# The last three normalisations: the mean taken off by ScalarE, scale and residual sum fused on VectorE

**Profile.** The page is one execution under the profiler, slowest core; times in us unless marked ns, Lnnn a source line. Parts: engine busy times, 40 slices in busy tenths (PEclk is TensorE's granted clock), DMA queues, the critical chain, the costliest instruction groups (busy, mean ns, idle before and its releaser), DMA issues.

```text
span 418.9 us, 9551 instructions
## 1 busy us (share of the span) xinstructions
PE 397.9 (95%) x3443; PEld 301.6 (72%) x3443; DVE 274.7 (66%) x644; ACT 207.1 (49%) x381; POOL 122.9 (29%) x179
## 2 busy tenths in 40 slices
PE   8998999999999999898989999999999999999992
PEld 8775557676767766575768999999995444489991
DVE  5565677987879777877674694222225898736786
ACT  2745748586776757556551113444447766411110
POOL 2424514335152525303402002211222220015651
PEclk9999999999999999999999999999999999999998
DMA  8735235373634636360146750011111111114532
GB/s 259 220 109 151 64 84 189 92 228 89 217 90 123 193 87 211 101 196 1 55 140 204 246 189 27 27 50 52 52 50 39 52 40 39 40 47 120 152 113 75
DMA packets 50772, 47.29 MB, mean 113 GB/s; under 512 B 5350, under 2 KB 45542, under 8 KB 50726
## 3 DMA queue, kind: packets, MB, share of 16 engines
q1 hardware_dynamic: 44795, 38.31, 30.7%
q0 software_dynamic: 1632, 4.46, 3.7%
q10 hardware_dynamic: 4299, 3.92, 2.8%
HBM read 25.19 MB, written 8.65 MB: 81 GB/s over the span
## 4 chain that ended last, share of the span: by engine, by line
PE 81%; DVE 9%; issue 3%; ACT 3%; POOL 2%; DVEq 0%; ACTq 0%; POOLq 0%
PE bank L1420 41%; PE bank L1752 7%; PE bank L1424 6%; PE bank L1597 6%; PE bank L1617 5%; PE bank L1558 4%; PE bank L1777 3%; DVE nmax L1087 2%; PE bank L1496 2%; PE bank L1544 2%; PE bank L1433 2%; PE bank L1486 1%; DVE wall L1117 1%; DVE stats_at L991 1%; POOL rstd_at L644 1%
## 5 line engine op out<-in xcount | busy, mean ns | idle before, releaser
L1087 DVE TENSOR_REDUCE nmax<-bank 128x2 f32<-128x512 f32 x112 | 74.3, 686 | 27.3 <-PE bank L1558 26.7
L1420 PEld LDWEIGHTS bank<-stacks,wall 128*128 128x128 f32 x512 | 59.8, 192 | 2.5 <-issue 1.9
L1420 PE MATMUL bank<-stacks,wall 128*128 128x128 f32 x512 | 61.2, 276 | 0.4 <-ACT stacks L909 0.4
L1293 DVE TENSOR_TENSOR stacks<-stacks,bank 128x512 f32<-128x512 f32 x34 | 23.3, 687 | 53.3 <-PE bank L1420 50.8
L873 ACT ACTIVATE pv<-bank 128x512 f32<-128x512 f32 x64 | 38.2, 603 | 34.1 <-PE bank L1617 33.2
L909 ACT ACTIVATE stacks<-bank 128x512 f32<-128x512 f32 x34 | 20.3, 597 | 64.2 <-PE bank L1420 49.6
L873 ACT ACTIVATE wall<-bank 128x512 f32<-128x512 f32 x64 | 38.3, 606 | 24.9 <-PE bank L1617 24.8
L1617 PE MATMUL bank<-stacks 99*128 99x256 bf16 x256 | 48.8, 274 | 1.4 <-ACT wall L873 0.9
L1420 PE MATMUL bank<-wall,stacks 128*128 128x256 f32 (+1 forms) x208 | 49.2, 380 | 0.0
L1558 PE MATMUL bank<-stacks 96*128 96x256 bf16 x224 | 42.3, 273 | 4.8 <-DVE nmax L1087 4.7
L716 POOL DMA_INDIRECT stacks<-x_sc,row_i x18 | 20.3, 1125 | 89.2 <-PE bank L1424 70.1
(11 more groups left out here) (212 smaller groups left out, 795.0 us busy)
## 6 DMA issues: line engine op xcount, KB each, us to landing
stacks<-low_sb SPq DMA_DIRECT2D x144, 64.0 KB, 2.0
wall<-gate_up SPq DMA_DIRECT2D x8, 1024.0 KB, 5.5
wall<-down SPq DMA_DIRECT2D x8, 512.0 KB, 6.6
y_exp<-stacks ACTq DMA_DIRECT2D x18, 128.0 KB, 1.7
x_tok<-wall SPq DMA_DIRECT2D x8, 256.0 KB, 2.5
stacks<-x_tok SPq DMA_DIRECT2D x16, 128.0 KB
out<-stacks SPq DMA_DIRECT2D x8, 256.0 KB, 2.4
stacks<-low_sb SPq DMA_DIRECT2D x12, 128.0 KB, 2.4
```

What stands on the lines that cost most here:

```text
L1087: dve.tensor_reduce(nmax[:, half, qt, 2 * pair:2 * pair + 2], two(sm_bank[u % 2]), AX.X, ALU.max, negate=True).then_inc(sm["sm_max"], 1)
L1293: dve.tensor_tensor(to, sg, fu[:, :], ALU.mult).then_inc(sm["h_sb"], 1)
L1420: last = pe.matmul(out_ap, lhsT, rhs, start=(n == 0), stop=(n == len(pairs) - 1))
```

**Starting point.**

| what | before |
|---|---|
| median of 3 runs | 421.07 us (421.01 to 421.08) |
| profiled execution | 420.75 us |
| its span | 418.9 us |
| PE busy | 397.9 us (95%) |
| DVE busy | 274.7 us (66%) |
| ACT busy | 207.1 us (49%) |
| POOL busy | 122.9 us (29%) |
| last two PE slices of 40 | 9, 2 tenths |

**Computes.**

```python
x = x + _layernorm(attention(_layernorm(x)))
x = x + _layernorm(experts(_layernorm(x)))

def _layernorm(x, axis=-1, eps=1e-05):
    m = jnp.mean(x, axis=axis, keepdims=True)
    v = jnp.var(x, axis=axis, keepdims=True)
    return (x - m) / jnp.sqrt(v + eps)

# experts: top-1 of 8 routed, plus one shared, which all tokens pass
routed = einsum(up * silu(gate), down_proj)      # of the tokens of each expert
out = silu(x @ shared_gate_w) * (x @ shared_up_w) @ shared_down_w + routed.sum(axis=0)
```

**Change tried.** For the last three pairs VectorE also writes the negated mean (`less_mean`). ScalarE adds it to z in place, one activation a tile, and signals `centred`. VectorE then multiplies by the power and adds the input in one operation a tile. Pairs 0 to 4 stay as they are. Two semaphores are new.

```diff
+        minus_m = ffn[:, 4136:4140].rearrange("p (n g) -> p n g", n=2)
...
         @block.scalar
             run_ffn(act, body)
+            for c in (HALF - 3, HALF - 2, HALF - 1):
+                act.wait_ge(sm["minus_ready"], c - HALF + 4)
+                for g in range(2):
+                    z = z_of(c, c % 2)[:, g, :]
+                    act.activation(z, z, ACT.Identity, bias=minus_m[:, c % 2, g:g + 1]).then_inc(sm["centred"], 1)
...
             def last_part(c):
                 ...
                 dve.tensor_scalar(var_f[:, p, :], mv_f[:, p, :, 1], EPS, None, ALU.add
                                   ).then_inc(sm["out_var"], 1)
+                less_mean(c)
...
+            def less_mean(c):
+
+                dve.tensor_scalar(minus_m[:, c % 2, :], mv_f[:, c % 2, :, 0], -1.0, None, ALU.mult
+                                  ).then_inc(sm["minus_ready"], 1)
 
             def last_out(c):
-                normalise(c, c % 2)
-                plus_x(c)
+                dve.wait_ge(sm["out_rstd"], c + 1)
+                dve.wait_ge(sm["centred"], 2 * (c - HALF + 4))
+                for g in range(2):
+                    z = z_of(c, c % 2)[:, g, :]
+                    dve.scalar_tensor_tensor(z, z, rstd_f[:, c % 2, g:g + 1], x_sb[:, c + HALF * g, :], ALU.mult, ALU.add
+                                             ).then_inc(sm["fin_last" if c >= HALF - 2 else "fin_ready"], 1)
 
             def final(c, n, p):
                 ...
+                if c == HALF - 3:
+                    less_mean(c)
 
             def between_last():
-                normalise(HALF - 3, 1)
-                plus_x(HALF - 3)
+                last_out(HALF - 3)
                 first_part(HALF - 1)
```

More of the change, by code:

```diff
@@ L307, in program @@
             xl_in0 xl_in1 xT_ps xT_sb g_ps u_ps sg_sb h_sb hT_ps hT_sb w_first w_second gate_dve gate_act up_dve up_act down_dve y_ps ys_sb y_out0 y_out1
-            gathered0 gathered1 gathered2 gathered3 gathered4 gathered5 gathered6 gathered7 z_ready zn_ready fin_ready fin_last out_done0 out_done1""".split()
+            gathered0 gathered1 gathered2 gathered3 gathered4 gathered5 gathered6 gathered7 z_ready zn_ready fin_ready fin_last minus_ready centred out_done0 out_done1""".split()
         sm = {n: sem(n) for n in names}
@@ L1369, in plus_x @@
                     dve.tensor_tensor(z_of(c, c % 2)[:, g, :], z_of(c, c % 2)[:, g, :], x_sb[:, c + HALF * g, :], ALU.add
-                                      ).then_inc(sm["fin_last" if c >= HALF - 2 else "fin_ready"], 1)
+                                      ).then_inc(sm["fin_ready"], 1)
+            def less_mean(c):
+                dve.tensor_scalar(minus_m[:, c % 2, :], mv_f[:, c % 2, :, 0], -1.0, None, ALU.mult
+                                  ).then_inc(sm["minus_ready"], 1)
             def last_out(c):
-                normalise(c, c % 2)
-                plus_x(c)
+                dve.wait_ge(sm["out_rstd"], c + 1)
[4 more added lines that the diff above has]
+                                             ).then_inc(sm["fin_last" if c >= HALF - 2 else "fin_ready"], 1)
             def final(c, n, p):
```

**Predicted.** After TensorE's last products at 411.04 us VectorE alone was to set the kernel's end. 3 x 0.57 - 2 x 0.1 - 0.2 is 1.3 us, stores may cost 0.1: 1.2 us less, 419.85 us, between 419.3 and 420.4.

**Effect.** The edit hardly moved the run time (-0.35%).

The changed kernel takes 419.62 us (median of 10 runs, 419.15 to 420.69) against 421.07 us of the kernel before (10 runs, 420.45 to 421.53): a ratio of 0.9965, 95% interval 0.9955 to 0.9975, some 1.45 us less (1.05 to 1.9 by the interval). The profiled execution took 420.22 us, its span is 418.4 us; that one lies 0.6 us above the median of the changed kernel, and the profiled one of before (420.75 us) 0.3 us under its own, so that the two spans differ by 0.5 us only.

A forecast was written before the change was run, and what follows sets the result against it.

The forecast's parts named there:

- Each of the three pairs: End of kernel: all three last pairs save on VectorE; the last pair's start moves 0.4 us to 411.5, behind TensorE's 411.04.
- the forecasts with and without that pair's share: Third pair from last old: 420.3 us with its share, 419.6 without; it alone new: ratio 0.9985 with, 1.000 without.
- The saving of a pair: VectorE, last three pairs: four operations of some 1.45 us become two fused ones of about 0.88, saving about 0.57 us each.
- The negated mean: New small VectorE operation: 0.17 us alone, about 0.1 in a row, counted for the last two pairs only.
- The wait of the last pair: Before the last fused operations: VectorE done near 413.95, ScalarE near 414.1; with the signals VectorE waits about 0.2 us.
- The last two stores: At the kernel's end: the two last stores come closer together, which may cost 0.1 us.
- The way to a slower kernel: ScalarE loads another table, 1.28 us, and activations from SBUF take 0.65 us each: 421.2 us; chance of slower 0.03.

**Why the prediction was right, and where its terms were off.**

**The main cause of the gain.** In the end stage VectorE works almost without a gap and sets the end of the kernel, and ScalarE, idle there, took over a part of its work. The stage, from the start of TensorE's last products to the end of VectorE's last operation, went from 8.85 to 7.38 us, by 1.47 us; the medians went from 421.07 to 419.62. With the fusion kept and the subtraction given back to VectorE the stage took 9.08 us: without ScalarE nothing is left of the gain. That kernel took 421.42 us, with a ratio of 0.9992 (0.9979 to 1.0006) to the kernel before, which leaves room for 0.9 us at most. The fused form is thought to be needed all the same, as the shape that leaves VectorE one operation a tile when the mean is already off; no run took the mean off on ScalarE and left scale and addition apart.

**Each of the three pairs counts on VectorE's path.** The prediction summed all three, on the grounds that VectorE would still come to the last pair behind TensorE's last product, by some 0.46 us. So it was, by 0.29 us (TensorE ends at 412.01, VectorE's addition for the last pair starts at 412.30): with only the third pair from last put back in the old form the stage took 8.05 us, and with only that pair in the new form 8.19 us, so that it is worth 0.67 and 0.66 us. The times of these two kernels have intervals of about 0.13% to each side, hold the forecasts with and without that pair's share, and lean to those without it. But the times also hold the opening of the kernel, whose length differs by up to 1.5 us between executions (one early group of TensorE's products starts between 22.15 and 23.69 us, and from there to the last group all take 385.20 to 385.25 us); the stage, with its fixed start, does not, and it gives the pair its share.

**The saving of a pair was forecast too small.** The prediction took 0.57 us, from 1.45 less 0.88; it measured 0.65 us. The 1.45 runs from start to start, and 0.88 to the end of the second fused operation. The next operation starts 0.79 us behind the first one, before that end. Three pairs make that 0.24 us.

**The negated mean** was taken as 0.1 us in each of the last two pairs and costs 0.07 and 0.08. For the third pair from last it was to vanish in a wait for TensorE, and it did: VectorE's product for the last tile starts 0.28 us behind the start of TensorE's last group before and after. There was no room for more: ahead of that product a wait of 0.22 us is recorded before, and none after.

**The wait of the last pair was forecast with one holder only, and too short.** This is the step that missed. The prediction said that VectorE, done with the fused operations of the pair before, would wait about 0.2 us for ScalarE alone. Counted like that, from the end of those operations at 414.62 us to the start of the last ones at 414.89, the wait is 0.27 us; counted from 414.54, where VectorE could have gone on, it is 0.35 us. And the variance to the power of -0.5, which GpSimd works out and by which the last operations multiply, holds them as well as ScalarE: ScalarE's work ends at 413.88 + 0.91 = 414.79, the power at 413.85 + 0.93 = 414.78. With ScalarE's work for the last pair left out the stage shortened by 0.07 us only; with the need for the power gone too, by 0.34 us. The power had taken 0.79 us there before and takes 0.93 now, and the prediction had not reckoned with it at all.

**The last two stores** were given 0.1 us for coming closer together. The span ends 2.63 us behind VectorE's end before and after, so they cost nothing that shows.

Together: 3 x 0.65 - 0.15 - 0.35 is 1.45 us, where 3 x 0.57 - 2 x 0.1 - 0.2 - 0.1 made 1.2. The saving, the negated mean and the stores were off by 0.24, 0.05 and 0.1 us to one side, the wait by 0.15 to the other. Of this 0.15, 0.08 had to cancel: the saving of the last pair but one and the wait behind it were both counted from the same end of an operation, and what the one lacks the other lacks too. The other 0.07 cancelled by luck. 419.62 us lies 0.23 under the forecast 419.85, inside its range; with an interval of 1.05 to 1.9 us the times alone could not tell a gain of 1.2 us from one of 1.45.

**The way to a slower kernel** named a table load of 1.28 us and activations of 0.65 us. Neither came: the trace after has the same two table loads as before, and the activations from SBUF take 0.50 us. The Trainium skill, "ScalarE: Activation LUTs", section "Table sets: the hidden batching unit", says that cheap functions such as identity are in every set; by that rule no load was to be expected behind the Silu, and the trace agrees with its two loads. The same page, section "What ACT_TABLE_LOAD costs", gives an activation with a per-partition bias some 280 ns plus 0.833 ns an element; 256 elements make an estimate of 493 ns by that page, and the trace's mean of 500 ns agrees.

**What to carry to other kernels.**

Where one engine works without gaps up to the end, count what each operation adds from its start to the start of the next one, and look for an idle engine that can do a part of it while a third one has its own latency; fusing operations alone may give nothing. Before calling a wait one engine's, see when the other inputs of the waiting operation were done: here two producers ended within 0.01 us of each other, and leaving one of them out won 0.07 us of 0.35. A change of 0.15% in an end stage is better read from a stretch of the trace with a fixed start than from medians whose runs spread by 0.4%: here the medians leaned to the wrong side three times, while an opening that differs by up to 1.5 us from one execution to the next was in every time and in no stretch.

**What was not expected of the hardware.**

GpSimd's small power, 128x2, takes longer when VectorE has just begun to read SBUF, and the longer the more of VectorE's operation is still to come. The timeline of the changed kernel has 0.69 us for it beside an operation that reads PSUM and one of statistics, and 0.93 us when it starts 0.10 us behind the first fused operation. These two rows of the same timeline belong to the third pair from last:

```profile
407.83 0.42 DVE L1352 TENSOR_TENSOR stacks<-stacks,pv 128x256 f32<-128x256 f32 x1
407.93 0.89 POOL L645 TENSOR_TENSOR stacks<-stacks,neg_half 128x2 f32<-128x2 f32 x1 [2.21 <-DVE stacks L1417]
```

And these to the kernel with that pair in the old form, where the power starts 0.18 us behind the same operation and not 0.10:

```profile
407.77 0.42 DVE L1352 TENSOR_TENSOR stacks<-stacks,pv 128x256 f32<-128x256 f32 x1
407.95 0.82 POOL L645 TENSOR_TENSOR stacks<-stacks,neg_half 128x2 f32<-128x2 f32 x1 [2.21 <-DVE stacks L1417]
```

Two SBUF tensors are not needed for it. These rows show the power of the last pair beside VectorE's work for the pair ahead of it, which reads one tensor: first the subtract-and-scale in the kernel before, then the subtraction in the kernel that keeps the fusion and takes the mean off on VectorE:

```profile
413.30 0.73 DVE L1339 TENSOR_SCALAR stacks<-stacks 128x256 f32<-128x256 f32 x2
413.47 0.79 POOL L644 TENSOR_TENSOR stacks<-stacks,neg_half 128x2 f32<-128x2 f32 x1 [0.69 <-DVE stacks L1363]
```

```profile
414.90 0.61 DVE L1381 TENSOR_SCALAR stacks<-stacks 128x256 f32<-128x256 f32 x2
415.08 0.73 POOL L645 TENSOR_TENSOR stacks<-stacks,neg_half 128x2 f32<-128x2 f32 x1 [0.69 <-DVE stacks L1364]
```

Over the 0.69 us the excess is 0.20 and 0.13 us beside the two additions, 0.24 beside the fused operation, 0.10 and 0.04 beside the last two. Start plus excess lies 0.30, 0.31, 0.34, 0.27 and 0.22 us behind VectorE's start, and one operation of VectorE takes 0.42, 0.42, 0.48, 0.41 and 0.35 us there: each time the excess ends 0.11 to 0.14 us before VectorE's operation does, as if the power's input were read only when VectorE had read its own. The Trainium skill, "SBUF — State Buffer", section "SBUF: two separate sides", says that GpSimd and VectorE, when VectorE is in a two-port mode or has two SBUF inputs, contend for a shared pair of ports, which the one that starts first gets for its whole instruction. The rows agree with that in direction; in which mode the operations with one tensor ran is not in the records, and no run took the overlap alone away.

A scalar per partition may also have a price on VectorE: in that last kernel an operation with one such scalar took 347 ns for 128x256, where the old form with two took 408 ns; the fused operation with one took 479 ns and the plain addition 421. In both comparisons the slower operation also does one step of arithmetic more, and no run separates the two.
